# Which scan steps take their decays from SBUF, and where softplus, out-projection and its norm stand in a unit

### What is the reference?

```python
def mamba_block(x, in_w, conv_w, conv_b, xproj_w, dt_w, dt_b, A_log, Dp, out_w):
    xi, z = split(x @ in_w.T)                       # 2 x 256 channels
    xc = silu(causal_conv(xi, conv_w) + conv_b)
    dbc = xc @ xproj_w.T                            # 8 ranks, 16 B, 16 C
    dt = softplus(dbc[..., :r] @ dt_w.T + dt_b)
    A = -exp(A_log)
    def step(h, inp):
        dA = exp(dt_t[..., None] * A)               # the decays, 16 states
        h = dA * h + (dt_t * x_t)[..., None] * B_t[:, None, :]
        y = einsum('bdn,bn->bd', h, C_t)
    y = (scan(step) + xc * Dp) * silu(z)
    return y @ out_w.T
out_f = layernorm(x + mamba(x, forward weights))
out_b = layernorm(x + flip(mamba(flip(x), backward weights)))
h = 0.5 * (out_f + out_b)
out = layernorm(h + gelu(h @ w1.T + b1) @ w2.T + b2)
```

### What was edited?

Of the states whose decays lie in SBUF in every unit, 9 is replaced by 12. The following unit's softplus moves from step 9 to 10 and the copies that stood in step 10 to 9, its dt projection on TensorE from step 8 to 9, GpSimd's dt * x from step 11 to 13. The preceding unit's out-projection, in steps 9 and 10 before, stands whole in step 11, its variance in 12 (11), its inverse root in 13 (12), its norm and sum in 15 (13, 14). In the first units the patch embedding's chunks shift accordingly.

```diff
-LATE_PE = {(0, 10): [("chunk", 2, 0)], (0, 11): [("chunk", 2, 1)], (0, 12): [("chunk", 2, 2)],
-           (0, 13): [("chunk", 2, 3)], (0, 14): [("chunk", 2, 4)], (0, 15): [("chunk", 2, 5)],
+LATE_PE = {(0, 11): [("chunk", 2, 0)], (0, 12): [("chunk", 2, 1)], (0, 13): [("chunk", 2, 2)],
+           (0, 14): [("chunk", 2, 3), ("chunk", 2, 4)], (0, 15): [("chunk", 2, 5)],
...
-    return k in (8, 9) or (n > 0 and d == 1 and k in (1, 2))
-SBUF_STEPS = {8: ((0, 2), (0, 3)), 9: ((0, 4), (0, 4)), 1: ((-1, 15), (-1, 15)), 2: ((-1, 15), (-1, 15))}
+    return k in (8, 12) or (n > 0 and d == 1 and k in (1, 2))
+SBUF_STEPS = {8: ((0, 2), (0, 3)), 12: ((0, 4), (0, 4)), 1: ((-1, 15), (-1, 15)), 2: ((-1, 15), (-1, 15))}
...
 def project_pe(pe, n, d, k, gated=None):
-        elif k == 8:
+        elif k == 9:
...
 def project_act(act, n, d, k):
-        elif k == 9:
+        elif k == 10:
             act.preload_act_table_set(SOFTPLUS)
             softplus(act, n, d, 0)
             softplus(act, n, d, 1)
             act.preload_act_table_set(LOG_EXP)
-        elif k == 10:
+        elif k == 9:
             act.wait_ge(s.res1.sem, s.res1.at(n, d + 1))
...
 def project_pool(pool, n, d, k):          # third part of C, k == 13
             pool.wait_ge(s.third.sem, s.third.at(n, d + 1))
-        elif k == 11:
             pool.wait_ge(s.dx.sem, s.dx.at(n, 2 * d + 2))
...
 # TensorE, unit
-                    if k in (9, 10) and (n, d) != units[0]:
-                        out_project(*preceding(n, d), False, (k - 9,))
-                    elif k == 11 and (n, d) != units[0]:
+                    if k == 11 and (n, d) != units[0]:
+                        out_project(*preceding(n, d), False, (0, 1))
+                    elif k == 12 and (n, d) != units[0]:
                         a, e = preceding(n, d)
                         variance(LN_F + e, a)
...
 # ScalarE, unit
-                        elif k == 12:
+                        elif k == 13:
                             inverse_root(LN_F + e, a)
...
 # GpSimd, unit
-                    elif k == 13 and d == 1:
+                    elif k == 15 and d == 1:
                         norm(LN_F, n)
-                    elif k == 14 and d == 1 and n < G - 1:
-                        shift_f(n)
-                    elif k == 13 and n:
+                        if n < G - 1:
+                            shift_f(n)
+                    elif k == 15 and n:
                         norm(LN_B, n - 1)
                         half_sum(n - 1)
```

More of the change, by code:

```diff
@@ L49 @@
 EARLY = 2
-LATE_PE = {(0, 10): [("chunk", 2, 0)], (0, 11): [("chunk", 2, 1)], (0, 12): [("chunk", 2, 2)],
-           (0, 13): [("chunk", 2, 3)], (0, 14): [("chunk", 2, 4)], (0, 15): [("chunk", 2, 5)],
+LATE_PE = {(0, 11): [("chunk", 2, 0)], (0, 12): [("chunk", 2, 1)], (0, 13): [("chunk", 2, 2)],
+           (0, 14): [("chunk", 2, 3), ("chunk", 2, 4)], (0, 15): [("chunk", 2, 5)],
            (1, 1): [("middle", 2, 0)], (1, 3): [("variance", 2, 0)],
-           (1, 10): [("chunk", 3, 0)], (1, 11): [("chunk", 3, 1)], (1, 12): [("chunk", 3, 2)],
-           (1, 13): [("center", 2, 1), ("chunk", 3, 3)], (1, 14): [("chunk", 3, 4)],
+           (1, 11): [("chunk", 3, 0)], (1, 12): [("chunk", 3, 1)],
+           (1, 13): [("center", 2, 1), ("chunk", 3, 2)], (1, 14): [("chunk", 3, 3), ("chunk", 3, 4)],
            (1, 15): [("variance", 2, 1), ("chunk", 3, 5)], (2, 1): [("middle", 3, 0)], (2, 3): [("variance", 3, 0)],
-           (2, 10): [("center", 3, 1)], (2, 12): [("variance", 3, 1)]}
+           (2, 11): [("center", 3, 1)], (2, 13): [("variance", 3, 1)]}
 LATE_ACT = {(0, 2): [("high", 2, 0)], (0, 3): [("high", 2, 1)], (0, 4): [("high", 2, 2)], (0, 5): [("high", 2, 3)],
@@ L63 @@
             (2, 2): [("squares", 3, 0)], (2, 4): [("root", 3, 0)], (2, 7): [("affine", 3, 0)],
-            (2, 11): [("squares", 3, 1)], (2, 13): [("root", 3, 1)]}
+            (2, 12): [("squares", 3, 1)], (2, 14): [("root", 3, 1)]}
 LATE_POOL = {(0, 3): [("low", 2, 0)], (0, 4): [("low", 2, 1)], (0, 5): [("low", 2, 2)], (0, 6): [("low", 2, 3)],
@@ L68 @@
              (1, 10): [("low", 3, 4)], (1, 11): [("low", 3, 5)], (2, 1): [("x", 2, 0)],
-             (2, 6): [("normalize", 3, 0)], (2, 14): [("x", 3, 0)]}
+             (2, 6): [("normalize", 3, 0)], (2, 15): [("x", 3, 0)]}
 EPS = 1e-5
@@ L704, in first_front @@
                 if (n, c) == (0, 5):
-                    M.project_pe(pe, 0, 0, 8)
+                    M.project_pe(pe, 0, 0, 9)
                 elif (n, c) == CONV_AT:
@@ L794, in step @@
                                 .then_inc(a_exp, 1)
-                        for k in (10, 9):
+                        for k in (9, 10):
                             M.project_act(act, 0, 0, k)
@@ L828, in between @@
                     pool.wait_ge(convw_in, 2)
-                    for k in (13, 11):
+                    for k in (13,):
                         M.project_pool(pool, 0, 0, k)
```

### Where does the old version spend its time?

How to read it: one execution, slowest core, us unless ns; L and a number is a source line. 1 busy time by engine, 2 the same in 40 slices (tenths; PEclk the granted TensorE clock), 3 DMA queues, 4 the chain that set the end, 5 groups by cost and what they waited for, 6 DMA issues and landing times. The chain is left out here.

```text
span 609.8 us, 6548 instructions; the slowest of 8 cores (598.4 to 609.8 us)
## 1 busy us (share of the span) xinstructions
PE 523.5 (86%) x1992; PEld 300.8 (49%) x1992; DVE 434.3 (71%) x510; ACT 386.6 (63%) x661; POOL 334.7 (55%) x232
## 2 busy tenths in 40 slices
PE   0984899988999898999989889989689899899845
PEld 0541444544454454544445445444246677676643
DVE  1103889988989999899999998999894324564413
ACT  3356584597569777659687757877464758756403
POOL 1904689559869694778696596886770101000002
PEclk9995797998998999899899899899999899999988
DMA  7506306204132401500510510420006900000031
GB/s 209 180 1 164 130 10 205 80 1 160 55 140 51 164 0 21 172 22 2 160 53 1 161 53 2 137 94 1 0 1 209 339 3 1 1 2 0 1 105 53
DMA packets 13408, 47.93 MB, mean 79 GB/s; under 512 B 1638, under 2 KB 5547, under 8 KB 12478
## 3 DMA queue, kind: packets, MB, share of 16 engines
q1 hardware_dynamic: 12238, 46.73, 24.5%
q10 hardware_dynamic: 1136, 0.79, 0.5%
HBM read 45.46 MB, written 2.06 MB: 78 GB/s over the span
## 5 line engine op out<-in xcount | busy, mean ns | idle before, releaser
L1700 POOL TENSOR_TENSOR mb_rings<-scan 128x788 f32<-128x788 f32 x128 | 232.2, 1837 | 14.7 <-DVE mb_rings L1791 12.8
L1791 DVE TENSOR_TENSOR_SCAN mb_rings<-mb_ps,mb_rings 128x788 f32<-128x788 f32 x106 | 190.0, 1793 | 19.4 <-ACT mb_ps L1525 13.4
L1354 PE MATMUL mb_ps<-mb_rings,ident 128*128 128x394 f32 x512 | 200.3, 514 | 0.0
L1525 ACT ACTIVATE mb_ps<-scan,neg_a 128x394 f32<-128x394 f32 x212 | 116.9, 584 | 74.2 <-DVE mb_rings L1791 72.1
L1802 DVE TENSOR_TENSOR mb_rings<-mb_rings,mb_ps 128x788 f32<-128x788 f32 x128 | 122.2, 955 | 13.9 <-PE mb_ps L1342 8.1
L1354 PEld LDWEIGHTS mb_ps<-mb_rings,ident 128*128 128x128 f32 x512 | 98.8, 198 | 55.4 <-issue 18.1
L1342 PE MATMUL mb_ps<-mb_bc,sel 96*128 96x394 bf16 x128 | 44.1, 345 | 33.1 <-DVE mb_rings L1802 29.1
L1147 ACT ACTIVATE mb_rings<-mb_ps,cols 128x394 f32<-128x394 f32 x64 | 36.4, 591 | 36.9 <-PE mb_ps L1098 36.8
L1791 DVE TENSOR_TENSOR_SCAN mb_rings<-scan,mb_rings 128x788 f32<-128x788 f32 x22 | 55.9, 2543 | 2.8 <-POOL mb_rings L1700 2.8
L1342 PEld LDWEIGHTS mb_ps<-mb_bc,sel 96*128 96x128 bf16 x128 | 12.6, 98 | 81.8 <-DVE mb_rings L1802 57.0
L1131 PE MATMUL mb_conv_ps<-mb_rings,mw 128*128 128x394 f32 x128 | 52.3, 505 | 0.0
(11 more groups left out here) (262 smaller groups left out, 798.0 us busy)
## 6 DMA issues: line engine op xcount, KB each, us to landing
scan<-b_rows SPq DMA_DIRECT2D x32, 788.0 KB, 7.0
scan<-in_modes_w SPq DMA_DIRECT2D x4, 2048.0 KB
tk_pix<-in_pixels SPq DMA_DIRECT2D x2, 1176.0 KB, 11.5
late_pix<-in_pixels SPq DMA_DIRECT2D x2, 1176.0 KB, 8.2
mw<-in_moe_w SPq DMA_DIRECT2D x2, 1024.0 KB
tk_taps<-in_taps SPq DMA_DIRECT2D x1, 1024.0 KB
out<-fi_res SPq DMA_DIRECT2D x4, 197.0 KB, 3.2
by_mode<-mx_rows SPq DMA_DIRECT2D x2, 256.0 KB, 3.6
```

What stands on the lines that cost most here:

```text
L1354: mm = nc.tensor.matmul(y_ps[:, half, 0:T], S.ident[:], hc[:, k % RING, half], start=False, stop=(k == NS - 1))
L1525: return nc.scalar.activation(out, dt[:, d, half], ACT.Exp, scale=S.neg_a[:, d, half, k:k + 1])
L1700: nc.gpsimd.tensor_tensor(db[:, k % RING], dtx[:, d], bs[:, k].unsqueeze(1).to_broadcast([P, 2, T]), ALU.mult).then_inc(s.db.sem, 1)
L1791: nc.vector.tensor_tensor_scan(hst[:, k % RING].rearrange("q h t -> q (h t)"), decays.place(S, (n, d, k)), db[:, k % RING].rearrange("q h ...
```

### What were the times without the change?

| | |
|---|---|
| median of 3 runs | 610.93 us (608.73 to 611.8) |
| the profiled execution | 611.59 us; span of its slowest core 609.8 us |
| spans of the cores | 598.4 to 609.8 us |
| busy: TensorE, its weight loads | 523.5 us (86%), 300.8 us (49%) |
| busy: VectorE | 434.3 us (71%) |
| busy: ScalarE, GpSimd | 386.6 us (63%), 334.7 us (55%) |
| scans | 128, started between 58.4 and 453.9 us |

### Faster or slower?

Faster: a run takes 2.9% less time than it did.

The kernel after takes 593.9 us, the kernel before 611.4 us when timed beside it: ratio 0.9713, 95% interval 0.9681 to 0.9745, so 17.5 us or 2.9% less. Some runs of every kernel but one (two of the six here, 607.68 and 662.77 us) have a few cores at a lower clock than the rest and take longer; times and ratios leave them out unless they are named. The profiled execution took 593.88 us, its slowest core (core 7) 592.0 us. The eight cores now lie between 589.7 and 592.0 us; before they lay between 598.4 and 609.8 us. So the gain has two parts: the quickest core of before, against core 7 of after, gives 6.4 us, and the spread between the cores gives the rest. The 6.4 us understate what the scans gained: that core of before was also quick behind its last scan, 151.9 us against 154.4 us in core 7 of after and 155.9 us in the slowest core of before.

A forecast was written before the change was run, and what follows sets the result against it. The prediction took VectorE's path through the scan stage (16 steps per unit, eight units) to bound the kernel. Its terms summed as 610.9 - 6 - 2 + 2 = 604.9; it predicted 605 us, range 597 to 612.

The forecast's parts named there:

- The wait for the decays behind the softplus: Before step 11's scan: its 0.91 us wait for ScalarE's decays was to go in seven units, -6 us.
- The other SBUF state costs the same surcharge: Scans from SBUF: their number stays 22, and step 12 was to pay the same surcharge as step 9, 0 us.
- GpSimd's drives gain 2 us: dt-product moved from step 11 to 13: drives no longer queue behind the softplus, a quarter of 8.7 us, -2 us.
- The unsplit out-projection costs 2 us: Out-projection and residual matmul in one step: product 12 may wait about 0.5 us longer in some units, +2 us.
- its strongest rival: Out-projection at step 11: product 12 waits 1.5 us in seven units, step 14's decays about 1 us late; 614 us; slower 0.12.

### Why was the prediction right in its direction and wrong in its size?

The main cause of the gain of 17.5 us has two halves of like size. One is TensorE's clock: the kernel before, with nothing changed but six small matmuls in each unit that keep TensorE busy in a gap, took 602.18 us, 8.4 us less (ratio 0.9862). The other is the schedule: what is left of the ratio, 0.9713 / 0.9862 = 0.985, is about 9 us, and at full clock the scans take 379.8 us, against 389.2 us in the core of before that was all but spared by the clock's falls, and 387.9 us in the slowest core of before with the six matmuls. The forecast had 6 us of the second half and nothing of the first; it said 605 us, with 597 to 612, and 593.9 us came.

- **The wait for the decays behind the softplus, 6 us.** Right. VectorE's waits for ScalarE's decays fell from 13.4 to 7.1 us. The 0.91 us before the scan of step 11 are gone in the six middle units, and the eight steps 10, each from the start of its scan to that of scan 11, sum to 20.6 us in place of 26.7. But it takes the whole change. With the two SBUF states changed alone this wait grew to 1.64 us; with the moves alone, states as before, it went to the scan of step 12 as 2.11 us and the kernel took 633.35 and 630.42 us.
- **The other SBUF state costs the same surcharge, 0 us** (a scan from SBUF took 2.54 us, one from PSUM 1.79, wherever it stood). Wrong; this is the first step that failed. A scan that reads both operands from SBUF takes 1.78 us alone; one that starts while a GpSimd product runs takes longer by about what is left of that product (2.72 us in core 7 of before for a scan that started 0.65 us into a 1.71 us product: 0.94 us more, where 1.06 us were left). At step 9 such a product ran in seven of eight units. At step 12 GpSimd now waits for the softplus, since dt * x stands there in its order. So in six of eight units the scan came first and took 1.78 us, and in five of them GpSimd's product was the one held back, for instance 3.15 us in place of 1.86. The eight scans of step 9 fell from 19.6 to 14.3 us, those of step 12 rose from 14.3 to 15.8 us: together 3.8 us where the forecast had nothing. With the states changed alone, and GpSimd's order as before, scan 12 took 2.52 us. The Trainium skill, "SBUF — State Buffer", section "Who interferes with whom", says that a VectorE instruction with two SBUF inputs and a GpSimd one that reads SBUF exclude each other, and that the order of issue decides who blocks. By that rule, this case's traces agree, from both sides: 2.72 us where GpSimd was first, 3.15 us for GpSimd where VectorE was.
- **GpSimd's drives gain 2 us.** Wrong: VectorE's waits for GpSimd went from 8.7 to 9.6 us. GpSimd still stands behind the softplus, two steps later, and while a wait of 1.19 us in the first unit is gone, two in the second grew from 1.55 and 0.31 us to 2.16 and 1.34. In all, steps 13, 14 and 0 gave back 4.4 us.
- **The unsplit out-projection costs 2 us.** Too dear. In the kernel after, the product of step 12 waits for TensorE in no unit; the forecast had 0.5 us in some, its strongest rival 1.5 us in seven. VectorE's waits for TensorE fell from 8.1 to 6.6 us, but that is the clock: the core of before that was nearly all at full clock had 6.3 us of them, so at like clock they rose by 0.3 us. The 2.65 us were read in a stretch at the lower clock; at the full clock the same four passes took 1.49 us.
- **TensorE's clock: no term.** This was the largest miss. The profile of before showed an 8 in tenths in its row of the granted clock about once a unit, and the forecast had nothing for it. In the slowest core of before the clock fell in every unit, behind a gap in TensorE's work at steps 8 and 9; the core that was all but spared (one fall in the first seven units, at the same idle time in the gap) ran its scans in 389.2 us, 6.3 us less, and ended 11.4 us sooner. In the kernel after all eight cores had a mean clock of 1.00 from 70 to 415 us, and in four of its six runs every core took 588.9 to 592.2 us. Time is counted on the slowest of eight cores, and in every run of before that gives its cores, the slowest took 607 us or more. The Trainium skill, "TensorE: Matmul & The Clock Gate", part 1 ("The HAM clock gate"), says that the clock is gated by how busy the array has been, and that when it switches differs from run to run. The first fits what the added matmuls show, though idle time alone does not tell (below). The second fits what is seen here, that cores with the same program differ, but no run tests it.

What stays open: why the kernel after has no falls in this stage. Its gap is not smaller. Between the starts of scans 8 and 10 of the fifth unit TensorE was idle for 1.34 us of 6.67 in the slowest core of before, where the clock fell, for 1.33 us of 6.65 in the core that kept it, and for 1.45 us of 6.11 in the kernel after. With the two SBUF states changed alone the idle time there was 0.78 us, and in one core the clock fell even so. So idle time there does not decide it by itself, though filling it removed the falls; the runs do not show what else does. With the moves alone four cores had a mean clock of 0.93 from 70 to 415 us, so it is not the moves by themselves that keep it up.

### What carries over to other kernels?

Read the granted clock core by core before pricing a change: here about 1.2 idle us of TensorE in 4 us, off the path, stood before the slowest core's stretch at half clock, and a duration read there is not the instruction's own. When one operand must move to SBUF, choose the step by what GpSimd is doing when VectorE's instruction starts, and not by how much it does on the average. And where a wait is moved by reordering, look for the next instruction that stands directly behind it; here the order of the work alone cost 3%, and it paid together with the place of the decays.

### What did the runs show of the hardware?

- TensorE's clock fell behind a gap that was short, and not in every core: in core 2 of before the 4 us with 2.82 us busy, 1.18 us idle, were followed by 4 us at a mean of 0.57. Six matmuls of 128x112 in fp32, 1.49 us a unit, took the falls away from 70 to 415 us in all eight cores of the profiled run. The length of the gap does not tell alone: with 1.45 us idle between scans 8 and 10 the kernel after kept the clock, with 0.78 us a core of the kernel with the two states changed alone lost it.
- Of a scan from SBUF and a GpSimd product, the one that starts second is held back for most of what is left of the other, and the one that starts first is not slowed: 1.78 us for the scan beside a GpSimd product that took 3.15 us, and 1.71 us for the product beside a scan that took 2.72 us.
- The clock can also be low for a long stretch later on: with nine added matmuls a unit the kernel after took 612.1 us, as its experts' stage ran at a clock of 0.81 in the core shown, against 0.95 without them. All ten runs of that kernel had cores of this kind; with six matmuls a unit in the kernel before none of four runs had. But a run of the kernel after without any added matmuls also had two cores at 605.3 and 605.9 us, with a mean clock of 0.93, so it is not shown that the matmuls cause it.
